# GpSimd splits the second layer's first feed-forward weights ahead of widening the next tile's queries

## Chip, cores and metric

The kernel runs on one core of a Trainium2 chip. The metric is the device time of one execution in microseconds (us); lower is better. TensorE (PE) does the matrix products, VectorE (DVE) and ScalarE (ACT) the elementwise work that reads the PSUM banks, GpSimd (POOL) elementwise work in SBUF, and SyncE (SP) issues DMA transfers.

## What is computed

A macaron block over 4 batches of 1024 tokens with 256 features: a mixture-of-experts layer, two retention layers, and the mixture-of-experts layer again, each behind a layer norm. The change lies in the two retention layers (`i` is the layer):

```python
for i in range(N_LAYERS):
    ln_x = layer_norm(x, ln1_g[i], ln1_b[i])
    p = ln_x @ proj_w[i] + proj_b[i]
    q, k, v, xo = jnp.split(p, 4, axis=-1)
    ...
    scores = jnp.einsum('bhld,bhmd->bhlm', q, k) * D[None]
    ret = jnp.einsum('bhlm,bhmd->bhld', scores, v)
    ret = ret.transpose(0, 2, 1, 3).reshape(Bx, Lx, D_MODEL)
    ret = ret * jax.nn.silu(xo)
    x = x + ret @ reto_w[i] + reto_b[i]
    h = layer_norm(x, ln2_g[i], ln2_b[i])
    h = jax.nn.gelu(h @ ffn1_w[i] + ffn1_b[i], approximate=False) @ ffn2_w[i] + ffn2_b[i]
    x = x + h
```

## The kernel before

The 4096 tokens are cut into 8 tiles of 512. The retention part runs one step for each tile and layer: steps 0 to 7 are the first layer, 8 to 15 the second. Each engine has its program written out by hand in its own `step(a)`, where `a` is the step's tile, `b` the tile before it (whose feed-forward network runs a step late), and `after(a, 1)` the next tile. Each engine takes its instructions in the order of that code; semaphores alone tie the engines together.

A float32 product with a weight is made of three products of a rounded high part and the rest (`hi`, `lo`), so every operand is split: ScalarE writes the high part, and a subtraction gives the low part. For the weights of the second layer ScalarE makes `w1_hi` and GpSimd `w1_lo` from the weights that SyncE has loaded; the first feed-forward matrix is done in two pieces (`FFN1`), each an operation of 128x1024 elements on GpSimd (line 2042). They are needed by the feed-forward products of tile 8, which run in step 9.

Near the end of step 8 the work stands in this order, on each engine:

- GpSimd: the low parts of the gated result (`low_gated`, line 2060) and of the next tile's normalised input (`low_a`, 2052); the widening of the next tile's queries (`widen_queries`, 2047, two operations of 128x1024, each waiting for one of VectorE's two query blocks); the two weight pieces; `low_b` (2056); a bias (2070).
- ScalarE: `high_a`, the two pieces of `w1_hi` (line 1939), the square roots of the norms (1944), the gate.
- VectorE: `scale_a` (2177); the norm of the tile after next (`normalise_1`, line 2157, four TENSOR_SCALAR of 128x256 from SBUF to SBUF, which wait for ScalarE's root); `add_feed` (2278) and `add_retention` (2269), which wait for TensorE; the measures of norm 2; queries and keys (2192); `normalise_2` (again line 2157, four operations); the masked scores (2224); `scale_b` (2177); the values (2213).
- TensorE: `feed_out`, `project_out`, `project`, the first `scores` of the next tile (2508), which wait for the widened queries and the keys; `turn_b` (2452), which waits for `normalise_2`; `project_values`.

The program prints names without numbers, so `l_xn` stands for `xn` and `xn2`, and `l_w` for `w1` and `w2`.

Of the kernel before, what the change touches and what calls it, by code (L numbers as in the profile page):

```python
# [99 lines left out]
def run(program):  # L100
    for _ in program:
        pass
# [1629 lines left out]
def whole(n):  # L1732
    return Tile(n, n % NT, n // NT, n // 2, n % 2)


def after(a, by):

    if isinstance(a.n, int):
        return whole(a.n + by)
    return Tile(a.n + by, a.at + by, a.layer, None, None)  # L1740


def retention(nc, h_sb, ident, eps, ins, x_dram, home, first_moe, next_moe, held, x_stored):

    tag = "l"
    with ExitStack() as ctx:
# [109 lines left out]
        def around(a):  # L1856

            if a is None:
                return whole(NL * NT - 1), 0
            b = None if is_number(a, 0) else after(a, -1)  # L1860
            left = NL * NT - 1 - a.n if isinstance(a.n, int) else 2
            return b, min(left, 2)

        def finishes(b):

            return b is not None and not (isinstance(b.n, int) and b.n <= NT) and b.layer == NL - 1

        def is_number(a, n):

            return isinstance(a.n, int) and a.n == n  # L1870
# [19 lines left out]
        with nc.Block() as block:  # L1890

            @block.sync
            def _(sp):
                def load(kind):
                    for n in kind:
                        w, _, _, src = pieces[n]
                        sp.dma_start(w, src).then_inc(weight_in[n], 16)

                view = x_dram.rearrange("(t s p) d -> t p s d", s=SUB, p=P)
                first_moe.sync(sp)  # L1900
                sp.dma_start(x_old[:, :, :], view[0]).then_inc(x_old_in, 16)
                sp.wait_ge(x_stored, 16 * X_STORES)
                sp.wait_ge(proj_done, BLOCKS * NT)
                load(PROJ)
                sp.wait_ge(based, NT)
                sp.dma_start(bias[:, 0, :], broadcast(ins["reto_b"][1])).then_inc(bias_in[0], 16)
                sp.wait_ge(reto_done, NT)
                load(RETO)
                sp.wait_ge(fed, NT)
                sp.dma_start(bias[:, 1, :], broadcast(ins["ffn2_b"][1])).then_inc(bias_in[1], 16)  # L1910
                sp.wait_ge(ffn1_done, KF * NT)
                load(FFN1)
                sp.wait_ge(ffn2_done, NT)
                load(FFN2)
                moe = next_moe.sync(sp)
                next(moe)
                for t in range(1, NT - 2):
                    sp.wait_ge(final_done, t)
                    sp.dma_start(x_old[:, :, :], view[t]).then_inc(x_old_in, 16)
                sp.wait_ge(v_done, 2 * (final.n + 1))  # L1920
                sp.wait_ge(k_done, KD * (final.n + 1))
                sp.dma_start(near_old[:, :, :], view[NT - 2]).then_inc(near_old_in, 16)
                next(moe)
                next(moe)
                sp.wait_ge(bT_done, final.n + 1)
                sp.dma_start(last_old[:, :, :], view[NT - 1]).then_inc(last_old_in, 16)
                run(moe)
# [109 lines left out]
            @block.gpsimd  # L2037
            def _(pool):
                def split_piece(n):
                    pool.wait_ge(w_hi_done, WEIGHT_PIECES + n + 1)  # L2040
                    w, hi, lo, _ = pieces[n]
                    pool.tensor_tensor(lo, w, hi.bitcast(F32), ALU.subtract).then_inc(w_lo_done, 1)

                def widen_queries(a):
                    for g in range(KD):
                        pool.wait_ge(q_done, KD * a.n + g + 1)
                        pool.tensor_tensor(q_wide[:, g, :, :], q[:, g, :].unsqueeze(1).broadcast_to([P, PH, TILE]),  # L2047
                                           pair_mask[:, :].unsqueeze(2).broadcast_to([P, PH, TILE]), ALU.mult).then_inc(wide_q_done, 1)

                def low_a(t):  # L2050
                    pool.wait_ge(a_hi_done, t.n + 1)
                    pool.tensor_tensor(a_lo[:, :, :], full[:, :, :], a_hi[:, :, :].bitcast(F32), ALU.subtract).then_inc(a_lo_done, 1)

                def low_b(t):
                    pool.wait_ge(b_hi_done, t.n + 1)
                    pool.tensor_tensor(b_lo[:, :, :], full[:, :, :], b_hi[:, :, :].bitcast(F32), ALU.subtract).then_inc(b_lo_done, 1)  # L2056

                def low_gated(t):
                    pool.wait_ge(g_hi_done, t.n + 1)
                    pool.tensor_tensor(g_lo[:, :, :], gated[:, :, :], g_hi[:, :, :].bitcast(F32), ALU.subtract).then_inc(g_lo_done, 1)  # L2060

                def add_bias(t, row, read, done, tile_now):
                    tile = h_sb[:, bass.ds(t.at * SUB, SUB), :]
                    pool.wait_ge(read, t.n + 1)
                    if tile_now is not None:
                        pool.wait_ge(scores_done, NQ * (SUB * tile_now.n + 3 - row) + 1)
                    if is_number(t, NT):
                        pool.wait_ge(bias_in[row], 16)
                    carry(4 + row)
                    pool.tensor_tensor(tile, tile, bias[:, row:row + 1, :].broadcast_to([P, SUB, D]), ALU.add).then_inc(done, 1)  # L2070

                def carry(k):

                    pool.tensor_tensor(pool_carrier[:, k:k + 1], norm1[:, 0, 0, 0:1], norm1[:, 0, 1, 0:1], ALU.mult)

                def finish(b):

                    tile = h_sb[:, bass.ds(b.at * SUB, SUB), :]
                    pool.wait_ge(xf_done, b.at + 1)
                    carry(0)  # L2080
                    pool.tensor_tensor(tile, tile, normf[:, 0:1, :].broadcast_to([P, SUB, D]), ALU.mult).then_inc(scaled, 1)
                    pool.wait_ge(scaled, b.at + 1)
                    carry(1)
                    pool.tensor_tensor(tile, tile, normf[:, 1:2, :].broadcast_to([P, SUB, D]), ALU.add).then_inc(shifted, 1)
                    pool.wait_ge(shifted, b.at + 1)
                    carry(2)
                    pool.wait_ge(x_old_in, 16 * (b.at + 1))
                    carry(3)
                    pool.tensor_tensor(tile, tile, x_old[:, :, :], ALU.add).then_inc(final_done, 1)

                def step(a):
                    b, more = around(a)
                    if a is None:
                        run(moe)
                        return
                    add_bias(a, 0, xn_done, based, a)
                    if more == 0:
                        pool.wait_ge(near_old_in, 16)
                        pool.tensor_tensor(near_old[:, :, :], near_old[:, :, :], normf[:, 1:2, :].broadcast_to([P, SUB, D]),
                                           ALU.add).then_inc(near_old_done, 1)  # L2100
                        next(moe)
                    for n, kind in ((NT - 1, PROJ), (NT, RETO), (NT + 1, FFN2)):
                        if is_number(a, n):
                            for piece in kind:
                                split_piece(piece)
                    low_gated(a)
                    if more:
                        low_a(after(a, 1))
                    if finishes(b):
                        finish(after(b, -1))  # L2110
                    if more:
                        widen_queries(after(a, 1))
                    if is_number(a, NT):
                        for piece in FFN1:
                            split_piece(piece)
                    if more:
                        low_b(a)
                    add_bias(a, 1, xn2_done, fed, after(a, 1) if more else None)

                moe = next_moe.gpsimd(pool)  # L2120
                next(moe)
                opening = first_moe.gpsimd(pool)
                next(opening)
                widen_queries(whole(0))
                run(opening)
                pool.memset(v_wide[:, :, :, :, :], 0.0).then_inc(wide_zero, 1)
                steps(pool, step)

            @block.vector
# [650 lines left out]
```

## Time and profile before

| | us |
|---|---|
| median of 3 runs | 1388.06 |
| lowest and highest of them | 1382.48, 1388.20 |
| the profiled execution's own time | 1384.22 |
| its span | 1382.4 |

The profile shows one execution. Its times are counted from the start of the span. The retention steps lie between about 340 and 1110 us; step 8 ends near 765 us. An operation's time on VectorE or GpSimd includes a time in which it has been issued and can't yet run.

### The profile page before, as it was taken

Reading aid. Unit: us, or ns where it says so; the run is one execution under the profiler, and the core shown is the slowest. Engines: PE = TensorE matmul, PEld = TensorE weight load, DVE = VectorE, ACT = ScalarE, POOL = GpSimd, SP = SyncE. Lnnn points to the kernel's source line nnn. Section 1 sums busy time; section 2 is a strip of 40 time slices with the busy share of each in tenths; the row PEclk is TensorE's granted clock in tenths of the full one; section 3 lists DMA queues with packets and bytes.
Section 4 is the critical chain, followed back from the end, with each engine's and each line's share of the span. In section 5 each row is a group of like instructions: output and inputs, shape, how many; then the busy total and the mean of one; then the engine's idle time right before and its main releaser. Section 6 shows DMA issues by size and latency. Waiting matters only on the chain.

```text
span 1382.4 us, 30727 instructions
## 1 busy us (share of the span) xinstructions
PE 1300.2 (94%) x11824; PEld 1070.0 (77%) x11824; DVE 990.0 (72%) x2391; ACT 616.0 (45%) x1034; POOL 573.5 (41%) x460
## 2 busy tenths in 40 slices
PE   5869999788999999999998999999999999999997
PEld 2449988466888888888887888888788776799964
DVE  5756566689777777776786777887877787755745
ACT  4626655432433433433433523423433756666631
POOL 0545371643332332332433434354355337273535
PEclk9979999999999999999999999999999999999999
DMA  9978798731000000000101000000000039587845
GB/s 318 381 256 253 228 332 295 231 130 32 2 2 1 2 2 1 2 1 2 36 13 62 2 1 16 2 16 14 4 17 17 19 104 368 177 273 222 259 140 155
DMA packets 113867, 151.63 MB, mean 110 GB/s; under 512 B 12224, under 2 KB 96192, under 8 KB 113728
## 3 DMA queue, kind: packets, MB, share of 16 engines
q1 hardware_dynamic: 99328, 114.02, 24.9%
q0 software_dynamic: 12288, 33.57, 7.3%
q8 instruction: 99, 1.62, 0.5%
q10 hardware_dynamic: 2112, 2.10, 0.5%
q14 instruction: 40, 0.33, 0.1%
HBM read 78.21 MB, written 71.43 MB: 108 GB/s over the span
## 4 chain that ended last, share of the span: by engine, by line
PE 64%; DVE 11%; ACT 2%; issue 1%; POOL 1%; SPq 1%; DMA 0%; DVEq 0%; ACTq 0%
PE l_w_ps L83 10%; PE l_w_ps L85 9%; PE l_w_ps L84 9%; PE l_banks L2508 4%; PE l_rm_ps L2541 4%; PE l_banks L83 2%; PE l_banks L84 2%; PE l_banks L85 2%; DVE l_probs L2224 2%; PE l_rm_ps L2533 2%; PE b_gu_ps L83 2%; PE b_gu_ps L84 2%; DVE l_f_lo L2255 2%; PE b_t_ps L415 2%; PE b_gu_ps L85 2%
## 5 line engine op out<-in xcount | busy, mean ns | idle before, releaser
L2224 DVE TENSOR_TENSOR l_probs<-l_banks,l_past 128x512 f32<-128x512 f32 x256 | 160.1, 683 | 29.9 <-PE l_banks L2508 29.7
L1965 ACT ACTIVATE l_act_f<-l_w_ps,l_ffn_b 128x512 f32<-128x512 f32 x120 | 82.7, 689 | 155.4 <-PE l_w_ps L85 150.6
L83 PE MATMUL l_w_ps<-l_w_hi,l_f_hi 128*128 128x256 f32 x496 | 142.8, 288 | 2.5 <-DVE l_f_lo L2255 2.4
L84 PE MATMUL l_w_ps<-l_w_lo,l_f_hi 128*128 128x256 f32 x496 | 139.7, 282 | 0.0
L85 PE MATMUL l_w_ps<-l_w_hi,l_f_lo 128*128 128x256 f32 x496 | 139.6, 282 | 0.0
L83 PE MATMUL l_w_ps<-l_b_hi,l_w_hi 128*128 128x512 f32 x240 | 102.1, 425 | 1.8 <-POOL l_b_lo L2056 1.3
L2060 POOL TENSOR_TENSOR l_g_lo<-l_q,l_g_hi 128x1024 fp32r<-128x1024 f32 x16 | 39.1, 2447 | 151.6 <-ACT l_g_hi L1956 151.6
L2047 POOL TENSOR_TENSOR l_q_wide<-l_q,l_pair_mask 128x1024 f32<-128x1024 f32 x32 | 60.0, 1897 | 100.6 <-DVE l_q L2192 100.2
L804 POOL DMA_INDIRECT rows<-a_xn,a_pos_i x64 | 65.9, 1030 | 84.3 <-DMA rows<-a_zeros 40.3
L83 PEld LDWEIGHTS l_w_ps<-l_w_hi,l_f_hi 128*128 128x128 f32 x496 | 93.4, 188 | 6.9 <-issue 6.1
L2255 DVE TENSOR_TENSOR l_f_lo<-l_act_f,l_f_hi 128x512 fp32r<-128x512 f32 x128 | 85.5, 701 | 15.1 <-ACT l_f_hi L1966 15.1
L85 PE MATMUL l_w_ps<-l_b_hi,l_w_lo 128*128 128x512 f32 x240 | 94.7, 395 | 0.0
L84 PE MATMUL l_w_ps<-l_b_lo,l_w_hi 128*128 128x512 f32 x240 | 94.5, 394 | 0.0
L84 PEld LDWEIGHTS l_w_ps<-l_w_lo,l_f_hi 128*128 128x128 f32 x496 | 93.4, 188 | 0.0
L85 PEld LDWEIGHTS l_w_ps<-l_w_hi,l_f_lo 128*128 128x128 f32 x496 | 93.4, 188 | 0.0
L1944 ACT ACTIVATE l_std<-l_mv,eps 128x4 f32<-128x4 f32 x47 | 13.5, 296 | 172.6 <-DVE l_mv L2147 172.4
L813 POOL DMA_INDIRECT b_picked<-rows,b_pos_i x64 | 61.2, 956 | 67.2 <-DMA rows<-b_yb 46.1
L1966 ACT ACTIVATE l_f_hi<-l_w_ps,l_ffn_b 128x512 fp32r<-128x512 f32 x120 | 81.8, 681 | 0.0
L2070 POOL TENSOR_TENSOR x_sb<-x_sb,l_bias 128x1024 f32<-128x1024 f32 x32 | 76.5, 2390 | 0.0
L2508 PE MATMUL l_banks<-l_q_wide,l_kT 32*128 32x256 f32 x1024 | 74.2, 401 | 0.9 <-POOL l_q_wide L2047 0.8
L2157 DVE TENSOR_SCALAR l_xn<-x_sb,l_mv,l_rstd 128x256 f32<-128x256 f32 x128 | 69.6, 604 | 1.2
L2541 PE MATMUL l_rm_ps<-l_probs,l_v_wide 128*32 128x128 f32 x2048 | 69.8, 277 | 0.5 <-DVE l_v_wide L2213 0.5
(432 smaller groups left out, 3921.0 us busy)
## 6 DMA issues: line engine op xcount, KB each, us to landing
rows<-a_zeros SPq DMA_DIRECT2D x14, 1024.0 KB, 12.3
a_xb<-rows SPq DMA_DIRECT2D x46, 256.0 KB, 3.9
rows<-a_yb SPq DMA_DIRECT2D x46, 256.0 KB
b_xb<-rows SPq DMA_DIRECT2D x46, 256.0 KB, 3.4
rows<-b_yb SPq DMA_DIRECT2D x46, 256.0 KB, 3.4
a_w_in<-in_moe_w SPq DMA_DIRECT2D x15, 384.0 KB, 9.7
low_dram<-a_w_lo SPq DMA_DIRECT2D x15, 384.0 KB
b_w_lo<-low_dram SPq DMA_DIRECT2D x15, 384.0 KB
```

The costliest lines, as they stand in the source:

```text
L83: tensor.matmul(out, w_hi, x_hi, start=start, stop=False)
L84: tensor.matmul(out, w_hi, x_lo, start=False, stop=False)
L85: return tensor.matmul(out, w_lo, x_hi, start=False, stop=stop)
L804: pool.indirect_dma_start(own_rows[b], bass.IndirectOffsetOnAxis(ap=pos_i[:, b, k, c:c + 1], axis=0), normal(START[b] + c), None).then_inc ...
L1965: nc.scalar.activation(act_f[:, f, :], hidden_ps(b, f), ACT.Gelu, bias=ffn1_b[:, b.layer, f:f + 1]).then_inc(act_done, 1)
L1966: nc.scalar.activation(f_hi[:, f, :], hidden_ps(b, f), ACT.Gelu, bias=ffn1_b[:, b.layer, f:f + 1]).then_inc(f_hi_done, 1)
L2070: pool.tensor_tensor(tile, tile, bias[:, row:row + 1, :].broadcast_to([P, SUB, D]), ALU.add).then_inc(done, 1)
L2157: last = dve.tensor_scalar(dst(s), tile_of(t, s), mv[:, s, 0:1], rstd[:, s:s + 1], ALU.subtract, ALU.mult)
L2224: dve.tensor_tensor(probs[c % 2][:, r * w:(r + 1) * w].rearrange("p (h n) -> p h n", n=P), banks[:, r, :].rearrange("p (h n) -> p h n", n= ...
L2255: dve.tensor_tensor(f_lo[:, f, :], act_f[:, f, :], f_hi[:, f, :].bitcast(F32), ALU.subtract).then_inc(f_lo_done, 1)
L2508: last = pe.matmul(banks[:, r, g * PH * P:(g + 1) * PH * P], kT[rows, g, t], q_wide[rows, g, :, t], start=True, stop=True)
L2541: last = pe.matmul(ret_ps[r * QUAD:(r + 1) * QUAD, g * P:(g + 1) * P], v_wide[:, c, g * NQ + r, i:i + PH, :].rearrange("p i x -> p (i x)") ...
```

## The change

GpSimd's two weight pieces of step 8 are written ahead of `widen_queries` and no longer behind it. Nothing is added or taken away, and all other steps are as they were, since the condition holds at step 8 (`NT` is 8) alone.

```diff
@@ -2108,11 +2108,11 @@
                         low_a(after(a, 1))
                     if finishes(b):
                         finish(after(b, -1))
-                    if more:
-                        widen_queries(after(a, 1))
                     if is_number(a, NT):
                         for piece in FFN1:
                             split_piece(piece)
+                    if more:
+                        widen_queries(after(a, 1))
                     if more:
                         low_b(a)
                     add_bias(a, 1, xn2_done, fed, after(a, 1) if more else None)
```

On GpSimd's queue in step 8 (`l_w_lo` are the two weight pieces, `l_q_wide` the widened queries of tile 9):

```order
 L2060 TENSOR_TENSOR l_g_lo<-l_q,l_g_hi 128x1024
 L2052 TENSOR_TENSOR l_a_lo<-l_full,l_a_hi 128x1024
+L2042 TENSOR_TENSOR l_w_lo<-l_w,l_w_hi 128x1024 x2
 L2047 TENSOR_TENSOR l_q_wide<-l_q,l_pair_mask 128x1024 x2
-L2042 TENSOR_TENSOR l_w_lo<-l_w,l_w_hi 128x1024 x2
 L2056 TENSOR_TENSOR l_b_lo<-l_full,l_b_hi 128x1024
 L2074 TENSOR_TENSOR l_pool_carrier<-l_norm 128x1
```

The pieces move past two instructions, both of the widening. The queues of TensorE, VectorE, ScalarE and SyncE are the same in both kernels.

## Rows read from the trace of the kernel before

**Rows 1.** The page: span, busy time of TensorE, its granted clock in 40 slices.
```profile
span 1382.4 us, 30727 instructions
...
PE 1300.2 (94%) x11824; PEld 1070.0 (77%) x11824; DVE 990.0 (72%) x2391; ACT 616.0 (45%) x1034; POOL 573.5 (41%) x460
...
PEclk9979999999999999999999999999999999999999
```

**Rows 2.** Timeline of VectorE (start, us, instruction, idle before): `add_retention`, steps 6 to 9.
```profile
642.96 1.22 DVE L2269 TENSOR_TENSOR x_sb<-x_sb,l_rm_ps 128x1024 f32<-128x1024 f32 x1 [1.64 <-PE l_rm_ps L85]
...
694.44 1.22 DVE L2269 TENSOR_TENSOR x_sb<-x_sb,l_rm_ps 128x1024 f32<-128x1024 f32 x1 [1.63 <-PE l_rm_ps L85]
...
746.62 1.22 DVE L2269 TENSOR_TENSOR x_sb<-x_sb,l_rm_ps 128x1024 f32<-128x1024 f32 x1 [1.62 <-PE l_rm_ps L85]
...
803.12 1.22 DVE L2269 TENSOR_TENSOR x_sb<-x_sb,l_rm_ps 128x1024 f32<-128x1024 f32 x1 [1.63 <-PE l_rm_ps L85]
```

**Rows 3.** Timeline of GpSimd, 738 to 757 us (windows overlap).
```profile
738.77 2.40 POOL L2052 TENSOR_TENSOR l_a_lo<-l_full,l_a_hi 128x1024 fp32r<-128x1024 f32 x1 [1.37 <-ACT l_a_hi L1948]
750.41 3.75 POOL L2047 TENSOR_TENSOR l_q_wide<-l_q,l_pair_mask 128x1024 f32<-128x1024 f32 x2 [9.24 <-DVE l_q L2192]
...
752.26 1.89 POOL L2047 TENSOR_TENSOR l_q_wide<-l_q,l_pair_mask 128x1024 f32<-128x1024 f32 x1
...
754.12 4.76 POOL L2042 TENSOR_TENSOR l_w_lo<-l_w,l_w_hi 128x1024 fp32r<-128x1024 f32 x2
...
756.49 2.38 POOL L2042 TENSOR_TENSOR l_w_lo<-l_w,l_w_hi 128x1024 fp32r<-128x1024 f32 x1
```

**Rows 4.** Line 2157 in 744 to 766 us, and its timeline on VectorE.
```profile
L2157 DVE TENSOR_SCALAR l_xn<-x_sb,l_mv,l_rstd x4: 401/1892/2450, 752.9 to 758.9; 128x256 f32<-128x256 f32 x4
...
752.95 6.40 DVE L2157 TENSOR_SCALAR l_xn<-x_sb,l_mv,l_rstd 128x256 f32<-128x256 f32 x4
...
752.95 1.36 DVE L2157 TENSOR_SCALAR l_xn<-x_sb,l_mv,l_rstd 128x256 f32<-128x256 f32 x1
...
756.60 2.75 DVE L2157 TENSOR_SCALAR l_xn<-x_sb,l_mv,l_rstd 128x256 f32<-128x256 f32 x2
```

**Rows 5.** Timelines of VectorE and GpSimd at the end of step 6.
```profile
649.30 2.33 DVE L2157 TENSOR_SCALAR l_xn<-x_sb,l_mv,l_rstd 128x256 f32<-128x256 f32 x4
...
646.76 3.75 POOL L2047 TENSOR_TENSOR l_q_wide<-l_q,l_pair_mask 128x1024 f32<-128x1024 f32 x2 [9.25 <-DVE l_q L2192]
```

**Rows 6.** Timeline of TensorE: scores and `turn_b`, ends of steps 6 and 8.
```profile
652.12 1.09 PE L2452 MATMUL l_rm_ps<-ident,l_xn 128*128 128x128 f32 x8
...
751.87 0.39 PE L83 MATMUL l_w_ps<-l_a_hi,l_wp_hi 128*128 128x512 f32 x1
...
754.68 1.15 PE L2508 MATMUL l_banks<-l_q_wide,l_kT 32*128 32x256 f32 x16
...
759.40 1.44 PE L2452 MATMUL l_rm_ps<-ident,l_xn 128*128 128x128 f32 x8 [3.57 <-DVE l_xn L2157]
```

**Rows 7.** Windows: busy us (instructions) of each engine, granted clock, DMA share, GB/s.
```profile
755.00:760.00 5.00, 1.43 (x21) 1.01 (x14) 5.00 (x5) 0.48 (x1) 3.87 (x2) 1.00 0.00 0
760.00:763.00 3.00, 3.00 (x17) 3.00 (x16) 2.66 (x5) 0.55 (x1) 0.00 (x0) 0.50 0.00 0
...
651.00:656.00 5.00, 5.00 (x50) 4.61 (x50) 4.36 (x8) 1.66 (x2) 0.00 (x0) 1.00 0.01 3
```

**Rows 8.** Timeline of VectorE, 742 to 753 us.
```profile
742.23 0.18 DVE L2154 RECIPROCAL l_rstd<-l_std 128x4 f32<-128x4 f32 x1 [4.63 <-ACT l_std L1944]
742.44 1.38 DVE L2157 TENSOR_SCALAR l_xn<-x_sb,l_mv,l_rstd 128x256 f32<-128x256 f32 x4
743.77 1.22 DVE L2278 TENSOR_TENSOR x_sb<-x_sb,l_w_ps 128x1024 f32<-128x1024 f32 x1
...
752.07 0.75 DVE L2192 SCALAR_TENSOR_TENSOR l_kT<-l_banks,l_proj_b,l_key_decay 128x512 f32<-128x512 f32 x1 [0.42 <-PE l_banks L85]
```

**Rows 9.** Timelines of ScalarE and SyncE's queue, and issues to landing, 725 to 741 us.
```profile
738.60 1.99 ACT L1939 ACTIVATE l_w_hi<-l_w 128x1024 fp32r<-128x1024 f32 x2
...
728.65 0.81 SPq L1897 DMA_DIRECT2D l_w<-in_ffn_w  x2
...
l_w<-in_ffn_w SPq DMA_DIRECT2D x2, 512.0 KB, 4.8
```

## The prediction

> **What bounds the kernel now.** I read the page first: TensorE is busy for 94% of the span, and its granted clock is full in nearly every slice [rows 1]. So time is to be won only where TensorE stands still or loses its clock, and a change at one place in one step can only give back what that place loses. The next view is the timeline of VectorE at one instruction that every retention step has, `add_retention`, which waits for TensorE each time, so its starts are the steps' pace [rows 2]. Step 6 to 7 takes 694.44 - 642.96 = 51.48 us, step 7 to 8 takes 52.18, step 8 to 9 takes 803.12 - 746.62 = 56.50. Steps 6 and 8 have the same parity (first tile of a batch), so I set 8 against 6: 56.50 - 51.48 = 5.02 us are lost behind the `add_retention` of step 8. The offset of the two is 746.62 - 642.96 = 103.66 us; with it every time of step 6 becomes the time that step 8 would have without the loss.
>
> The timelines of GpSimd, VectorE and TensorE at the end of step 8 show where the loss is. GpSimd widens the queries from 750.41 to 754.16, and its two weight pieces follow without a gap, 754.12 to 758.88 [rows 3]. VectorE's `normalise_2` starts at 752.95 and takes 6.40 us for four operations, of which the fastest took 0.40 and the slowest 2.45 [rows 4]; the same four took 2.33 us in step 6, where GpSimd did nothing behind the widening [rows 5]. The slow operations end with GpSimd's: the first at 754.31, just behind the end of the widening at 754.15 (752.26 + 1.89); the third is held under the second weight piece (756.49 to 758.87) and the pair of the third and fourth ends at 759.35 [rows 3, 4]. So an operation of this kind on VectorE is held while a GpSimd operation runs, ends some 0.15 us behind it, and one gets in between two GpSimd operations that stand back to back. TensorE's `turn_b` waits for the last of the four: it idles 3.57 us and starts at 759.40, where step 6 would put it at 652.12 + 103.66 = 755.78, so 3.62 us late [rows 6]. Right behind the idle time, the granted clock is 0.50 from 760 to 763 us, half of the 2.4 GHz of the same stage in step 6, where it is 1.00 [rows 7]. The rest of the 5.02 us, 5.02 - 3.62 = 1.40 us, is what I put down to that half clock: `turn_b` alone takes 1.44 for 1.09 us [rows 6], and the value projections behind it run in the same stretch.
>
> **The change part by part.** *What it moves.* Two operations on GpSimd, 2.38 us each (4.76 together, rows 3), from behind the widening to ahead of it. No instruction is added, no wait, no DMA; no other queue changes.
>
> *Where they go.* GpSimd is done with `low_a` at 738.77 + 2.40 = 741.17 and now idles 9.24 us for the queries [rows 3]. The pieces need ScalarE's high parts: 738.60 to 740.59, and the load of the weights was issued at 728.65 to 729.46 with 4.8 us to landing, so it is in at about 734, 4.6 us ahead of ScalarE's use [rows 9]. Neither holds them up. Spaced as they are now, 2.37 us from start to start, they run 741.15 to 743.5 and 743.5 to 745.9. The widening isn't ready until 750.41, so the pieces fit with 4.5 us to spare.
>
> *What they hit there.* `normalise_1` of VectorE, 742.44 to 743.82, four operations of the same kind that now run in 1.38 us undisturbed [rows 8]. By the pattern above its first is held to 743.5 + 0.15, its second to 745.9 + 0.15 = 746.05, and the other two take 0.33 each: it ends near 746.7, 2.9 us late. `add_feed` (1.22 us) follows without a gap as now [rows 8], and ends at 747.9 instead of 745.0. TensorE needs it only for the gate blocks at 751.87 [rows 6], so 3.9 us of cover is left. `add_retention` now idles 1.62 us before 746.62 [rows 2]: it starts at 747.8, so 1.2 us late. The remaining 1.7 us of the delay are absorbed in that idle time.
>
> *What is late next.* The measures and queries shift by the same 1.2 us, and with them the widening: 750.41 becomes 751.6, and it ends at 751.6 + 3.75 = 755.35. The second key block has 0.42 us of idle time before it [rows 8], so `normalise_2` comes only 0.8 us later, at 753.7, is held once by the second widening operation until 755.5, as in step 6, and ends three fast operations later, at 756.5. In step 6 the same end lies 1.1 us behind the widening's [rows 5], which gives 756.5 too. TensorE's scores start at 754.68 with the first widened half (ready at 753.5); the second half is wanted about 0.6 us on, at 755.3, and is there at 755.35, so they lose at most 0.1 us. `turn_b` then starts at 756.5: against 755.78 it is 0.7 late, and TensorE has idled some 0.6 us rather than 3.57. With so short a pause I expect the full clock to stay, as in step 6 [rows 7].
>
> *Weighed against a rule.* The row shows that one VectorE operation gets in between GpSimd operations back to back [rows 3, 4]. The Trainium skill, SBUF — State Buffer, section Who interferes with whom, says that the port pair which the two engines share is held by whichever starts first for its whole instruction and that the other blocks fully. Read so that the GpSimd piece that is queued counts as first as well, all four operations of `normalise_1` would wait to 745.9 and end at 747.3; `add_feed` would end at 748.5, `add_retention` would be 1.8 us late rather than 1.2, and the sum would be 0.6 us less. That rule speaks against the place where the pieces go; the rows bear out the holding and not that reading.
>
> *Sum.* Lost now 5.02; still lost 0.6, where I take the middle between 0.5 (the held `normalise_2` frees VectorE for the masked scores at 756.5, where the scores end at about 756.0) and 0.7 (`turn_b`). The gain is 4.4 us. From below: if the whole 2.9 us delay of `normalise_1` reached the chain, 5.02 - 2.9 = 2.1. From above: 5.02, all of it. The profiled execution would go from 1384.22 to 1379.8. That execution stands 3.8 us under the median of the three runs, 1388.06; at the median the same gain gives **1383.7 us**.
>
> `low_b` waits for ScalarE's high part, which comes from `scale_b`, so it moves ahead with the chain; the weights are wanted by TensorE in step 9, together with `low_b`'s result, and are now ready at 745.9 rather than at 758.9. Step 9's weight pieces and its collisions stand at the same distance from everything else, and move with it.
>
> **Rivals.**
> 1. *The delay is handed on.* `normalise_1`'s 2.9 us go through to the queries and the widening, by some wait that I take as covered, and TensorE waits for the scores. For it: VectorE has only 1.62 us of idle time there. Against it: that idle time stands in the row. Gain 2.1 us, 1386.0.
> 2. *Nothing is won.* The 3.57 us of TensorE would be needed anyway, since another wait ends just behind `normalise_2`. For it: ScalarE's gate and VectorE's masked scores are close by. Against it: step 6 has all of these and doesn't wait. Time 1388.1.
> 3. *Slower.* The pieces wait for their weights ahead of the widening, and the queries of tile 9 wait with them. Place: GpSimd's queue at 741. They must start by 750.4 - 4.8 = 745.6 to cost nothing; each us later delays the scores by one, and from about 10 us of delay (start at 751, widening ended 4.4 us behind the 755.35 above) the kernel is slower than before. Needed is a load that lands at 744 or later instead of 734 (DMA issued at 728.65). With a load 15 us late it would be 1388.1 + 5 = 1393. Nothing in the rows points there.
>
> **How the numbers follow.** Chances: the forecast (gain from 3.4 to 5.0, so 1383.0 to 1384.7) 0.75; rival 1 0.14; rival 2 0.07; rival 3 0.04. The three runs span 5.7 us, more than the gain, so the range has to take in that spread: low is the lowest run less the gain, 1382.48 - 4.4 = 1378.1; high is the median with no gain and a little, 1388.4. This takes in rivals 1 and 2. A difference of 0.5%, 6.9 us, is about what a measurement of this kernel can tell from no change. The mechanism gives 5.0 us at most, so a gain of over 0.5% needs the runs' spread on its side: 0.12. Slower by over 0.5%: 0.03 (most of rival 3). Within: 0.85.
>
> **What would show it.** In the changed kernel: the two `l_w_lo` start at about 741.2 behind `l_a_lo`; `normalise_1` takes about 4.2 us instead of 1.38; `add_retention` of step 8 starts 1.2 us late and with nearly no idle time before it; the widening starts 1.2 us late; `normalise_2` takes about 2.8 us instead of 6.40; `turn_b` idles under 1 us and starts near 756.5; the clock stays at 1.00 from 760 to 763; the steps 8 to 9 by `add_retention` are about 50.9 us apart (56.50 - 4.4 - 1.2, since the first of the two is itself late). The forecast is wrong if `normalise_2` stays long under another GpSimd operation, if the scores wait for the widening, or if the idle time of TensorE turns up at another place of step 9.

## The result and the profile after

The changed kernel takes 1380.09 us (median of 13 runs, 1378.43 to 1385.38), the kernel before 1385.48 us (median of 13, 1382.43 to 1388.20). The ratio is 0.9964, with a 95% interval from 0.9954 to 0.9974, so the gain lies between 3.6 and 6.4 us. The forecast was a gain of 4.4 us and a time of 1383.7 us.

The timelines of VectorE and GpSimd of the changed kernel, at the place of [rows 3], [rows 4] and [rows 8] (start, us, instruction, idle time before it and what ended it):

```profile
737.39 2.40 POOL L2052 TENSOR_TENSOR l_a_lo<-l_full,l_a_hi 128x1024 fp32r<-128x1024 f32 x1 [1.37 <-ACT l_a_hi L1948]
739.74 4.79 POOL L2042 TENSOR_TENSOR l_w_lo<-l_w,l_w_hi 128x1024 fp32r<-128x1024 f32 x2
750.16 3.75 POOL L2047 TENSOR_TENSOR l_q_wide<-l_q,l_pair_mask 128x1024 f32<-128x1024 f32 x2 [5.63 <-DVE l_q L2192]
...
741.06 4.26 DVE L2157 TENSOR_SCALAR l_xn<-x_sb,l_mv,l_rstd 128x256 f32<-128x256 f32 x4
745.25 1.21 DVE L2278 TENSOR_TENSOR x_sb<-x_sb,l_w_ps 128x1024 f32<-128x1024 f32 x1
...
752.17 2.85 DVE L2157 TENSOR_SCALAR l_xn<-x_sb,l_mv,l_rstd 128x256 f32<-128x256 f32 x4
```

The pieces start where `low_a` ends. The first row of line 2157 is `normalise_1`, which now takes 4.26 us instead of 1.38 [rows 8]; the second is `normalise_2`, 2.85 us instead of 6.40 [rows 4]. The whole of this kernel's step 8 stands 1.4 us earlier in its span, since the first `add_retention` of all does; that part lies ahead of the change (below).

`add_retention` of steps 6 to 9, as in [rows 2]:

```profile
641.58 1.22 DVE L2269 TENSOR_TENSOR x_sb<-x_sb,l_rm_ps 128x1024 f32<-128x1024 f32 x1 [1.64 <-PE l_rm_ps L85]
693.06 1.22 DVE L2269 TENSOR_TENSOR x_sb<-x_sb,l_rm_ps 128x1024 f32<-128x1024 f32 x1 [1.63 <-PE l_rm_ps L85]
746.38 1.21 DVE L2269 TENSOR_TENSOR x_sb<-x_sb,l_rm_ps 128x1024 f32<-128x1024 f32 x1
797.25 1.22 DVE L2269 TENSOR_TENSOR x_sb<-x_sb,l_rm_ps 128x1024 f32<-128x1024 f32 x1 [1.63 <-PE l_rm_ps L85]
```

Step 7 to 8 now takes 53.32 us (52.18 before) and step 8 to 9 takes 50.87 (56.50 before). The `add_retention` of step 8 has lost its idle time and is 1.14 us late. Over both steps, 104.19 us against 108.68: 4.49 us are won here.

TensorE at the place of [rows 6] and the windows of [rows 7]:

```profile
753.30 1.37 PE L2508 MATMUL l_banks<-l_q_wide,l_kT 32*128 32x256 f32 x16
755.08 1.09 PE L2452 MATMUL l_rm_ps<-ident,l_xn 128*128 128x128 f32 x8 [0.41 <-DVE l_xn L2157]
```
```profile
755.00:760.00 5.00, 4.92 (x50) 4.67 (x50) 5.00 (x9) 2.21 (x2) 1.09 (x1) 1.00 0.01 3
760.00:763.00 3.00, 3.00 (x77) 2.33 (x70) 3.00 (x7) 0.34 (x2) 1.27 (x1) 1.00 0.00 0
```

`turn_b` has 0.41 us of idle time ahead of it instead of 3.57, takes 1.09 us instead of 1.44, and the clock is full. In exchange the scores take 1.37 us for 1.15 [rows 6]: their second half waits a little for the widening.

The profiled spans differ by 1382.4 - 1376.6 = 5.8 us, more than these 4.49. The rest lies in front of the retention: the first `add_retention` of all starts 1.40 us earlier in the changed kernel's profile, where no instruction was moved.

```profile
331.17 1.21 DVE L2269 TENSOR_TENSOR x_sb<-x_sb,l_rm_ps 128x1024 f32<-128x1024 f32 x1
```
```profile
332.57 1.21 DVE L2269 TENSOR_TENSOR x_sb<-x_sb,l_rm_ps 128x1024 f32<-128x1024 f32 x1
```

The first of these is of the changed kernel, the second of the kernel before. The start of this row varies from run to run: over the nine kernels that follow (one trace each) it lies between 329.6 and 335.0 us, and none of them changes anything ahead of it. The undisturbed steps behind it repeat to 0.15 us or less from kernel to kernel, where `normalise_2` keeps its form. So the experiments are read by the steps' pace, and their total times only beside it.

### The profile page after: what moved, and what is told of

Its sections match the earlier page's. It is cut to its first block, busy times and chain, and to the rows that moved or that the text cites. A ratio compares the mean times of both kernels' runs of the same rounds, so it can differ in the third digit from the quotient of the medians.

```text
span 1376.6 us, 30727 instructions
## 1 busy us (share of the span) xinstructions
PE 1300.9 (94%) x11824; PEld 1070.4 (78%) x11824; DVE 990.5 (72%) x2391; ACT 615.7 (45%) x1034; POOL 575.4 (42%) x460
## 3 DMA queue, kind: packets, MB, share of 16 engines
q8 instruction: 99, 1.62, 0.5%
## 4 chain that ended last, share of the span: by engine, by line
PE 60%; DVE 12%; POOL 4%; ACT 2%; issue 2%; DMA 1%; SPq 1%; DVEq 0%; ACTq 0%
PE l_w_ps L83 9%; PE l_w_ps L85 8%; PE l_w_ps L84 8%; PE l_rm_ps L2541 4%; PE l_banks L2508 4%; POOL rows L804 2%; DVE l_probs L2224 2%; PE l_rm_ps L2533 2%; PE l_banks L83 2%; PE l_banks L85 2%; PE l_banks L84 2%; DVE l_f_lo L2255 2%; PE b_t_ps L415 2%; DVE l_full L2177 1%; POOL l_b_lo L2056 1%
```

## The experiments

The measure in all of them is the time from `add_retention` of step 7 to that of step 9, two steps, so that a delay of the one in step 8 doesn't count twice. Undisturbed it is 103.66 us (51.48 + 52.18, [rows 2], from step 6 to 8). Each ratio is to runs of the kernel before taken beside that kernel; for the four from one piece on each side to no pieces these are 23, with a median of 1385.50 us.

| kernel | step 7 to 9, us | lost against 103.66 | total, median (runs) | ratio to before, interval |
|---|---|---|---|---|
| before | 108.68 | 5.02 | 1385.48 (13) | |
| changed | 104.19 | 0.53 | 1380.09 (13) | 0.9964 (0.9954 to 0.9974) |
| one piece on each side | 105.09 | 1.43 | 1380.32 (10) | 0.9961 (0.9948 to 0.9975) |
| both behind `low_b` | 110.05 | 6.39 | 1385.56 (10) | 0.9997 (0.9983 to 1.001) |
| both on VectorE | 103.65 | 0.0 | 1378.61 (6) | 0.995 (0.9931 to 0.9969) |
| no pieces | 103.66 | 0.0 | 1380.32 (6) | 0.9953 (0.9935 to 0.9971) |
| TensorE kept busy | 107.28 | 3.62 | 1382.46 (1) | |

My theory was that an operation of `normalise_2` is held while a GpSimd operation runs, that TensorE's wait for the held norm is the loss, and that the half clock behind that wait is the rest of it. Rivals were that the loss goes with GpSimd's queue or with what the weight pieces write, and that the 1.4 us have nothing to do with the clock.

**One piece on each side of the widening.**

```diff
@@ the changed kernel, GpSimd's step
                     if is_number(a, NT):
-                        for piece in FFN1:
-                            split_piece(piece)
+                        split_piece(FFN1[0])
                     if more:
                         widen_queries(after(a, 1))
+                    if is_number(a, NT):
+                        split_piece(FFN1[1])
```

> The first weight piece ahead of the widening, the second behind it. My theory (an operation of normalise_2 is held while a GpSimd operation runs, TensorE stands still for it, and only a long pause halves its clock): normalise_1 held once, about 2.5 us instead of 1.38; normalise_2 held by the widening and by one piece, about 4.4 us instead of 6.40; turn_b idle about 1.5 us, the clock stays full; from add_retention of step 8 to that of step 9 about 53.1 us (before 56.50, changed kernel 50.87 with its first end 1.2 us late). Rival (the loss goes with the work that GpSimd has behind the widening, clock included): half the loss stays, 54.0 us and a stretch of half clock. A kernel time some 3.4 us under before by the first, 2.5 by the second.

Measured: `normalise_1` 2.18 us, `normalise_2` 4.36 us, and on TensorE and in the window behind `turn_b`:

```profile
741.44 2.18 DVE L2158 TENSOR_SCALAR l_xn<-x_sb,l_mv,l_rstd 128x256 f32<-128x256 f32 x4
...
751.94 4.36 DVE L2158 TENSOR_SCALAR l_xn<-x_sb,l_mv,l_rstd 128x256 f32<-128x256 f32 x4
...
756.36 1.09 PE L2453 MATMUL l_rm_ps<-ident,l_xn 128*128 128x128 f32 x8 [1.53 <-DVE l_xn L2158]
...
756.00:760.00 4.00, 3.64 (x31) 3.64 (x32) 4.00 (x7) 0.94 (x1) 0.00 (x0) 1.00 0.01 4
```

Step 8 to 9 takes 52.94 us (53.1 expected by the theory, 54.0 by the rival). One piece behind the widening costs 1.43 us, two cost 5.02: not proportional. With one, the idle time is 1.53 us and the clock stays full behind it. The total times can't tell this kernel from the changed one; the 0.9 us between them show in the steps alone.

**Both pieces behind `low_b`.**

```diff
@@ the changed kernel, GpSimd's step
-                    if is_number(a, NT):
-                        for piece in FFN1:
-                            split_piece(piece)
                     if more:
                         widen_queries(after(a, 1))
                     if more:
                         low_b(a)
+                    if is_number(a, NT):
+                        for piece in FFN1:
+                            split_piece(piece)
```

> Both weight pieces behind the low part of b (the last split of the step), so off both norms. My theory: both norms run free (1.38 and 2.33 us), turn_b has no idle time, but the pieces end some 4.8 us behind the low part of b, and TensorE's first feed-forward product of step 9, which needs them, waits about 4.3 us: step 8 to 9 about 55.8 us, and if the clock halves again some 57. No gain over before. Rival (only the place ahead of low_b cost something, since low_b came late): the gain of the changed kernel is kept, about 51.5 us.

```profile
763.52 4.65 POOL L2042 TENSOR_TENSOR l_w_lo<-l_w,l_w_hi 128x1024 fp32r<-128x1024 f32 x2
...
768.32 0.77 PE L83 MATMUL l_w_ps<-l_b_hi,l_w_hi 128*128 128x512 f32 x1 [4.22 <-POOL l_w_lo L2042]
...
767.00:773.00 6.00, 4.68 (x20) 3.49 (x24) 1.98 (x3) 1.27 (x2) 1.18 (x1) 0.50 0.00 0
```

The norms are free, but the feed-forward product waits 4.22 us for the weights (4.3 expected), and the clock is half over the whole window, which starts 1.3 us ahead of that product: it fell while TensorE still waited. Step 8 to 9 takes 57.88 us, somewhat more than the 57 expected with the clock. So the pieces have a deadline: they can't simply go last. The rival, that only `low_b`'s lateness counted, falls.

**Both pieces on VectorE.**

```diff
@@ the changed kernel, GpSimd's step
-                    if is_number(a, NT):
-                        for piece in FFN1:
-                            split_piece(piece)
@@ VectorE's step
                     scale_a(after(a, 1))
+                    if is_number(a, NT):
+                        dve.wait_ge(w_lo_done, WEIGHT_PIECES + RETO[-1] + 1)
+                        for n in FFN1:
+                            dve.wait_ge(w_hi_done, WEIGHT_PIECES + n + 1)
+                            w, hi, lo, _ = pieces[n]
+                            dve.tensor_tensor(lo, w, hi.bitcast(F32), ALU.subtract).then_inc(w_lo_done, 1)
```

> The two pieces as the same subtraction on VectorE, in its idle time ahead of normalise_1. My theory: they take about 1.2 us each between 740 and 742.5, the first perhaps held by GpSimd's low part of a; normalise_1 is late by under 0.5 us and runs 1.4 us; add_retention of step 8 isn't late; normalise_2 about 2.3 us; step 8 to 9 51.5 us, and the whole 5.0 us are won against before, 0.6 more than by the change. Rival (VectorE has no room there, its work ahead of add_retention is on the path): add_retention of step 8 is late by 1 us or more, and nothing is won over the changed kernel.

```profile
736.76 3.64 DVE L2398 TENSOR_TENSOR l_w_lo<-l_w,l_w_hi 128x1024 fp32r<-128x1024 f32 x2 [2.15 <-ACT l_w_hi L1939]
740.33 0.17 DVE L2151 RECIPROCAL l_rstd<-l_std 128x4 f32<-128x4 f32 x1
740.53 1.39 DVE L2154 TENSOR_SCALAR l_xn<-x_sb,l_mv,l_rstd 128x256 f32<-128x256 f32 x4
...
743.63 1.22 DVE L2266 TENSOR_TENSOR x_sb<-x_sb,l_rm_ps 128x1024 f32<-128x1024 f32 x1 [0.59 <-PE l_rm_ps L85]
...
749.97 2.32 DVE L2154 TENSOR_SCALAR l_xn<-x_sb,l_mv,l_rstd 128x256 f32<-128x256 f32 x4
...
735.79 2.40 POOL L2052 TENSOR_TENSOR l_a_lo<-l_full,l_a_hi 128x1024 fp32r<-128x1024 f32 x1 [1.37 <-ACT l_a_hi L1948]
```

Nothing is left of the loss: step 8 to 9 takes 51.49 us, 5.03 us are won over both steps, and this is the fastest kernel of the study. One expectation missed: `normalise_1` is 1.1 us late, not under 0.5 (its reciprocal now stands 3.30 us ahead of `add_retention` instead of 746.62 - 742.23 = 4.39). The first piece, with both sources in SBUF, started at 736.76, under GpSimd's `low_a`, which ran until 738.19; it took 2.50 us and the second 1.21, so the first was held for 1.29 us. The idle time ahead of `add_retention` covered it: 0.59 us of 1.62 are left. By total times this kernel against the changed one, 0.995 and 0.9964, is not told apart; the 0.54 us between them are read from the steps.

**No pieces.**

```diff
@@ the changed kernel, GpSimd's step
-                    if is_number(a, NT):
-                        for piece in FFN1:
-                            split_piece(piece)
@@ ScalarE's step, behind the root for normalise_1
+                    if is_number(a, NT):
+                        act.wait_ge(w_lo_done, WEIGHT_PIECES + RETO[-1] + 1)
+                        for n in FFN1:
+                            act.wait_ge(w_hi_done, WEIGHT_PIECES + n + 1)
+                            nc.scalar.activation(pieces[n][2], pieces[n][0], ACT.Copy, scale=0.0).then_inc(w_lo_done, 1)
```

> The two pieces are left out on GpSimd; ScalarE fills the low part with zeros in its idle time instead, so the low parts of the first feed-forward weights of the second layer are left out of the result. It shows what the pieces cost in all. My theory: 5.0 us under before, step 8 to 9 51.5 us, 0.6 us less than the changed kernel's. Rival (the changed kernel's own delay of normalise_1 costs more than 0.6): more than 1 us under the changed kernel.

Step 8 to 9 takes 51.50 us, the two steps 103.66: as in the undisturbed steps, and 0.53 us under the changed kernel. That is the price of its delayed `normalise_1`; the rival (over 1 us) falls.

**More of the same work, elsewhere.**

```diff
@@ the changed kernel, GpSimd's step
                     if more:
                         widen_queries(after(a, 1))
+                    if isinstance(a.n, int) and a.n in (2, 4, 6):
+                        for i in range(a.n // 2):
+                            at = sum(range(a.n // 2)) + i
+                            if i:
+                                pool.wait_ge(wide_zero, at + 1)
+                            pool.tensor_tensor(b_lo[:, :, :], w2_hi[:, 0:4, :].rearrange("p (k a) d -> p k (a d)", k=KD).bitcast(F32),
+                                               w2_lo[:, 0:4, :].rearrange("p (k a) d -> p k (a d)", k=KD).bitcast(F32), ALU.subtract).then_inc(wide_zero, 1)
+                        pool.wait_ge(wide_zero, at + 2)
```

> The changed kernel with extra GpSimd work of the same size (128x1024 subtraction, results overwritten by low_b) behind the widening of steps 2, 4 and 6: one, two and three of them, each behind the one before with a semaphore between. My theory: each holds one operation of normalise_2 there: about 4.4, 6.4 and 8.4 us instead of 2.33; turn_b idle about 1.3, 3.6 and 6 us; loss of the step about 1.4 us with one (clock full), 5.0 with two (3.6 and half a clock's 1.4), about 7.5 with three. Rival (the loss comes from what the weight pieces do, as the weights that they write or the load): nothing is lost at steps 2, 4 and 6.

The rows are `normalise_2` and `turn_b` at steps 2, 4 and 6, and the windows behind `turn_b` at steps 2 and 4:

```profile
439.37 4.36 DVE L2165 TENSOR_SCALAR l_xn<-x_sb,l_mv,l_rstd 128x256 f32<-128x256 f32 x4
544.49 6.47 DVE L2165 TENSOR_SCALAR l_xn<-x_sb,l_mv,l_rstd 128x256 f32<-128x256 f32 x4
653.97 8.55 DVE L2165 TENSOR_SCALAR l_xn<-x_sb,l_mv,l_rstd 128x256 f32<-128x256 f32 x4
...
443.79 1.09 PE L2460 MATMUL l_rm_ps<-ident,l_xn 128*128 128x128 f32 x8 [1.54 <-DVE l_xn L2165]
551.02 1.97 PE L2460 MATMUL l_rm_ps<-ident,l_xn 128*128 128x128 f32 x8 [3.65 <-DVE l_xn L2165]
662.58 1.97 PE L2460 MATMUL l_rm_ps<-ident,l_xn 128*128 128x128 f32 x8 [5.73 <-DVE l_xn L2165]
...
442.00:446.00 4.00, 2.46 (x27) 2.21 (x20) 4.00 (x7) 0.00 (x0) 0.94 (x1) 1.00 0.00 0
549.00:556.00 7.00, 4.98 (x24) 4.98 (x25) 6.13 (x9) 1.39 (x2) 1.70 (x2) 0.51 0.00 0
```

Each operation more adds 2.1 us to the norm and as much to the idle time, at steps which have no weight pieces: it is the work and not what it writes. The steps take 52.96, 57.29 and 59.89 us instead of 51.5, so 1.5, 5.8 and 8.4 us are lost (1.4, 5.0 and 7.5 expected). The first agrees. The other two have more half clock than step 8 had: at step 4 it fell between 549 and 550 us, while TensorE still waited, and was full again only from 556, so it is 0.51 over the 7 us of the window; in the kernel before it was half from 760 and full again by 764 us. The total is 1393.86 us (4 runs) against 1385.03, ratio 1.0071 (1.0045 to 1.0096), so 6 to 13 us more; the steps give 15.6 lost and 4.5 won, 11.1 us more.

**Keep TensorE busy.** The kernel before, with

```diff
@@ TensorE
                 def turn_b(t):
+                    if is_number(t, NT):
+                        pe.wait_ge(retained, t.n + 1)
+                        for n in range(24):
+                            pe.transpose(rm_ps[:, n // 4 % 2, n % 4 * P:(n % 4 + 1) * P], ident[:, :], ident[:, :])
                     pe.wait_ge(xn2_done, t.n + 1)
```

> The kernel before, with 24 transposes of the identity on TensorE (about 3 us) ahead of turn_b of step 8, into the bank that turn_b overwrites. They fill its idle time and change nothing else; normalise_2 stays held for 6.40 us. If the half clock behind the pause is the 1.4 us that the wait itself doesn't explain, the clock stays full, turn_b takes 1.09 us, and step 8 to 9 takes about 55.1 us instead of 56.50. If the 1.4 us have another cause, 56.5 us.

```profile
752.21 6.41 DVE L2157 TENSOR_SCALAR l_xn<-x_sb,l_mv,l_rstd 128x256 f32<-128x256 f32 x4
...
755.02 2.84 PE L2463 MATMUL l_rm_ps<-ident 128*128 128x128 f32 x24
758.67 1.09 PE L2452 MATMUL l_rm_ps<-ident,l_xn 128*128 128x128 f32 x8 [0.81 <-DVE l_xn L2157]
...
759.00:763.00 4.00, 4.00 (x37) 3.83 (x39) 4.00 (x7) 1.62 (x2) 0.50 (x1) 1.00 0.01 4
```

The norm is held as before, but the clock is full and step 8 to 9 takes 54.98 us (55.1 expected), the loss over both steps 3.62 us instead of 5.02. The 1.40 us between them are the half clock, shown apart from the wait. The one total time, 1382.46 us beside 1381.47 of the kernel before, says nothing of this; one run of each can't.

**Which form of VectorE's operation is held.** Three kernels on the kernel before, with `normalise_2` written in pieces of each row, in all steps. The first:

```diff
@@ VectorE, normalise_2 (its root and reciprocal as they were)
-                    normalise("2", t, lambda s: xn2[:, s, :]).then_inc(xn2_done, 1)
+                    for s in range(SUB):
+                        for at, width in ((0, 255), (255, 1)):
+                            dst, src = xn2[:, s, at:at + width], tile_of(t, s)[:, at:at + width]
+                            if width > 1:
+                                dst, src = dst.rearrange("p (a b) -> p a b", a=3), src.rearrange("p (a b) -> p a b", a=5)
+                            last = dve.tensor_scalar(dst, src, mv[:, s, 0:1], rstd[:, s:s + 1], ALU.subtract, ALU.mult)
+                    last.then_inc(xn2_done, 1)
```

> The kernel before, with normalise_2 in all steps written as 255 elements (source in five rows of 51, result in three of 85) and 1 element apart, so that it can't be taken in two halves. By the Trainium skill, VectorE: DVE Perf Modes, section What auto-detection actually checks, such an operation doesn't run in the mode that uses both SBUF ports. If that mode is why it is held: normalise_2 isn't held by the pieces, takes about 2.5 us at step 8 as elsewhere, and step 8 to 9 is about 51.5 us, 5 us under before though the pieces stand where they stood. If every VectorE operation of this kind is held: 6.4 us or more, as before.

It is held: 6.74 us for the eight operations at step 8, 3.06 in step 6; the two steps take 109.19 us where this kernel's undisturbed ones take 103.94. By the expectation's words this is the outcome of the rival, that every operation of this kind is held. The total is 1389.44 us against 1385.03, ratio 1.0024 (1.001 to 1.0038); four more operations are issued in each step, and the undisturbed pair of steps takes 0.28 us more than in the kernel before. But both sides are contiguous, and may be one row of 255 to the engine, so this form didn't decide between the two. The second and third have a stride in the source that can't be folded away:

```diff
@@ in place of the widths (0, 255), (255, 1) of the form above: the second kernel
+                        for at, width, rows in ((0, 255, 85), (255, 1, 1)):
+                            if width > 1:
+                                dst, src = dst.rearrange("p (b a) -> p b a", b=rows), src.rearrange("p (a b) -> p b a", b=rows)
@@ the third kernel
+                        for at, width, rows in ((0, 252, 84), (252, 4, 4)):
+                            if width > 4:
```

> The kernel before, with normalise_2 in all steps in a form whose source and result differ in shape and are odd: 255 elements read in 85 groups of 3 with a stride, written in one row, and the last element apart. The order of the features in the normalised input of the feed-forward network is thereby changed in the result. The last form had source and result of 255 elements that may have counted as equal. If the mode that uses both SBUF ports is what is held, as the Trainium skill's page VectorE: DVE Perf Modes, section What auto-detection actually checks, has it, normalise_2 is no longer held: under 3.2 us at step 8 as in step 6, and step 8 to 9 near the other steps of its parity. If every such VectorE operation from SBUF to SBUF is held: 6.4 us or more at step 8.

> The control of the run before: the same strided reading, but of 252 elements in 84 groups of 3 and 4 elements apart, all even (the order of the features in the normalised input of the feed-forward network is changed in the result). If the stride frees the operation, normalise_2 is free here too; if evenness is what matters, it is held as in the kernel before, 6.4 us or more at step 8.

`normalise_2` and the weight pieces at step 8, the odd form in the first fence, the even in the second:

```profile
755.35 2.71 DVE L2178 TENSOR_SCALAR l_xn<-x_sb,l_mv,l_rstd 128x255 f32<-128x255 f32 x8
...
756.50 4.73 POOL L2042 TENSOR_TENSOR l_w_lo<-l_w,l_w_hi 128x1024 fp32r<-128x1024 f32 x2
```
```profile
752.59 7.31 DVE L2178 TENSOR_SCALAR l_xn<-x_sb,l_mv,l_rstd 128x252 f32<-128x252 f32 x8
...
753.76 4.73 POOL L2042 TENSOR_TENSOR l_w_lo<-l_w,l_w_hi 128x1024 fp32r<-128x1024 f32 x2
```

The odd form runs through under the same GpSimd operations, in 2.71 us (2.72 in step 6), and step 8 to 9 takes 51.51 us: the loss is gone with the pieces where they stood. The even form, with the same kind of stride, takes 7.31 us, and the step 57.44. So neither the stride nor the meeting of the two engines decides, but the shape.

The shape also sets the speed where nothing holds. In step 6 of both kernels (the groups of the long operations; then all eight of the even form, with the shortest, the median and the longest in ns):

```profile
L2178 DVE TENSOR_SCALAR l_xn<-x_sb,l_mv,l_rstd 128x255 f32<-128x255 f32 x4 | 2.3, 563 | 0.0
...
L2178 DVE TENSOR_SCALAR l_xn<-x_sb,l_mv,l_rstd 128x252 f32<-128x252 f32 x4 | 2.6, 650 | 0.0
...
L2178 DVE TENSOR_SCALAR l_xn<-x_sb,l_mv,l_rstd x8: 272/344/1370, 648.5 to 651.3; 128x252 f32<-128x252 f32 x4, 128x4 f32<-128x4 f32 x4
```

An operation of 255 elements takes 563 ns. Of the four of 252 one was held, for 1370 ns in all, which leaves (4 x 650 - 1370) / 3 = 410 ns for each of the others, as long as the 0.40 us of an original of 256 elements. The form that is held is the fast one. That both halves of a row are then worked at once, over both ports, is what the Trainium skill says of it (VectorE: DVE Perf Modes, Mode 2×_2P — use both read ports for one tensor). The trace agrees with its conditions, outermost dimensions that are both even, or equal (the same page, What auto-detection actually checks), in all three kernels, if the first is read as 255 and 255, odd and equal. That this mode is the one which contends with GpSimd is what the Trainium skill says under SBUF — State Buffer, Who interferes with whom, and the last two kernels agree: 7.31 us for the fast form under GpSimd's operations, 2.71 us for the slow one.

These two kernels change the order of the features, so they don't compute the block. They were run once each, 1381.38 us (odd) and 1389.22 (even) beside 1381.47 of the kernel before; the reading rests on the steps, since one run of each can't show a gain of 5 us.

## Why the prediction was right, point by point

- *The loss and its place* (5.02 us behind `add_retention` of step 8): right. Without the pieces the two steps take 103.66 us, just what step 6 gave.
- *Held norm, then TensorE* (3.62) *and half clock* (1.40): right; with TensorE kept busy 3.62 are lost and 1.40 are not.
- *Where the pieces go* (start behind `low_a`, no wait for the weights): right, 739.74 behind `low_a`'s start at 737.39.
- *`normalise_1` 4.2 us, `add_retention` 1.2 late*: 4.26 and 1.14. One operation gets in between two of GpSimd's; the reading by which all four wait would have given 4.9 us (742.44 to 747.3), and isn't what happens.
- *`normalise_2` about 2.8 us, `turn_b` idle about 0.6, 0.7 late*: 2.85 and 0.41. Counted from the `add_retention` of step 7, `turn_b` starts 0.68 us late (755.08 against 693.06 + 52.18 + 9.16 = 754.40, where 9.16 is its distance from `add_retention` in step 6, [rows 2, 6]), and the loss left is 0.53 us (0.6 forecast).
- *The scores lose at most 0.1 us*: too little; they take 0.22 us longer. That the scores wait for the widening was one of the signs named for a wrong forecast; the wait is there, but small, and lies inside the 0.53.
- *The sum*: 4.4 forecast, 4.49 in the steps. The 5.4 us between the medians are not told apart from this, as the interval from 3.6 to 6.4 holds it.
- *The baseline*: the forecast of 1383.7 us was made from a median of three runs, 1388.06; over 13 runs the kernel before has 1385.48, and by that the same gain gives 1381.1, beside 1380.09 measured. The size of the gain was right, and 2.6 us of the 3.6 between forecast and time are this term. So the times from 1383.0 to 1384.7, to which the prediction gave a chance of 0.75, were missed; the gain read from the steps lies inside the 3.4 to 5.0 behind them, and the time lies inside the wide range only because that was made to take in the runs' spread.
- *Rivals*: the delay handed on (2.1 us gained), nothing won, and slower are excluded by the steps' pace. That the weights come late was not tried with a late load; the kernel with the pieces behind `low_b` shows only that a wait of TensorE for these weights can cost more than the whole loss.

## What to carry to other kernels

When two engines share an access to SBUF, look at what stands beside an operation and not only at whether its engine is free: compare the time of the same instruction in a step with and without company, and move the work to where nothing urgent of the other engine runs, or only something with idle time behind it. Check the deadline on the other side too: last in the queue was worse here than in the way. Where the total time varies by more than the effect, the distance between two instances of one instruction in the trace settled differences of 0.5 us.

## What the hardware showed that I had not expected

- The price of a wait on TensorE isn't proportional to its length, and the length alone doesn't tell it. Idle times of 1.53 and 1.54 us cost 1.4 to 1.5 us in all, and the granted clock stayed full. Idle times of 3.57 us (before), 3.92 (the first odd form) and 4.49 (the even strided form) cost 5.0, 5.2 and 5.7 us against the undisturbed steps of the same kernel; behind each the clock was half for less than 4 us. Idle times of 3.65 us (two operations more), 4.22 (for the weights) and 5.73 (three more) cost 5.8, 6.4 and 8.4 us; there the clock fell during the wait and was half for more than 6 us. What sets apart 4.49 from 3.65 no run here shows.
- Whether VectorE's TENSOR_SCALAR is held by GpSimd hangs on its shape: 252 elements in a strided form are held, 255 in the same form are not. It has its price undisturbed: in step 6, where the widening is beside it, the even original takes 2.33 us with one operation held, and 1.38 with none [rows 5, 8], the odd form 2.72 us for eight operations with none held. No kernel that keeps the features' order was tried with it.
- VectorE's TENSOR_TENSOR with two SBUF sources was held too, by GpSimd's `low_a`: 2.50 us for the first piece, which started 1.43 us ahead of the end of `low_a`, and 1.21 us for the second.
